# One-pass quantization of x to raised integers, and one GpSimd sum per nested chunk on 62 chunks

## The diff under test

ScalarE quantizes x in one pass: it scales, adds 128 and writes unsigned 16-bit integers; the same bits are then read as float16, where each integer is that multiple of the smallest float16 step. The padding of `q` holds 128 too, and is set to zero before the second convolution. The host hands x with even and odd columns of each row apart. VectorE no longer rounds half an image after the first chunk. GpSimd's two sums of a nested chunk are one instruction on 784 elements, and both even chunks of images 1 to 31 are nested (62 chunks). The core of the diff:

```diff
+RAISED = 128
-NESTED = [(p, c) for p in range(2, B - 1) for c in (0, 2) if c == 2 or p % 4 != 1]
+NESTED = [(p, c) for p in range(1, B) for c in (0, 2)]
...
         def pixels(p, lo, hi):
-            return q[:, p % 2, 1 + lo:1 + hi, :].rearrange("p h (k c) -> p h k c", k=2)[:, :, :, 0:W2]
+            rows = q[:, p % 2, 1 + lo:1 + hi, :].bitcast(U16)
+            return rows.rearrange("p h (k c) -> p h k c", k=2)[:, :, :, 0:W2]
+
+        def pixels_in(p, lo, hi):
+            return ring[:, slot_b(p), lo * W:hi * W].rearrange("p (h k b) -> p h k b", k=2, b=W2)
...
         @block.gpsimd
-            nc.gpsimd.memset(q[:].rearrange("p n h w -> p (n h w)").bitcast(F32), 0.0).then_inc(cleared, 1)
+            nc.gpsimd.memset(q[:].rearrange("p n h w -> p (n h w)").bitcast(U16), RAISED).then_inc(cleared, 1)
...
-                op = nc.gpsimd.tensor_tensor(here[:, 0:2], here[:, 2:4], here[:, 4:5].broadcast_to([P, 2, CN2]), ALU.add)
-                if (p, c) in NESTED:
-                    op = nc.gpsimd.tensor_tensor(here[:, 2:4], here[:, 2:4], here[:, 5:6].broadcast_to([P, 2, CN2]),
-                                                 ALU.add)
-                op.then_inc(summed, 1)
+                rows = 2 if (p, c) in NESTED else 1
+                nc.gpsimd.tensor_tensor(here[:, 0:2 * rows].rearrange("p (r k) n -> p r k n", k=2),
+                                        here[:, 2:4].rearrange("p (r k) n -> p r k n", r=1).broadcast_to([P, rows, 2, CN2]),
+                                        here[:, 4:4 + rows].rearrange("p (r k) n -> p r k n", k=1).broadcast_to([P, rows, 2, CN2]),
+                                        ALU.add).then_inc(summed, 1)
...
-            nc.gpsimd.memset(q[:, :, :, 0:1], 0.0).then_inc(edge_cleared, 1)
+            nc.gpsimd.memset(q[:, :, 0:HP:HP - 1, :], 0.0).then_inc(edge_cleared, 1)
+            nc.gpsimd.memset(q[:, :, 1:1 + H, 0:QP:QP - 1], 0.0).then_inc(edge_cleared, 1)
...
         @block.scalar
-            def scale(p, rows):
-            ...
-            def round_half(p, h):
-            ...
+            def quantize(p, h):
+                lo, hi = HALVES[h]
+                if h == 0 and p >= SLOTS:
+                    act.wait_ge(x_loaded[slot_b(p)], 16 * loads_b(p))
+                if h == 0 and p >= 2:
+                    act.wait_ge(own_done, (p - 1) * CH)
+                nc.scalar.activation(pixels(p, lo, hi), pixels_in(p, lo, hi), ACT.Identity,
+                                     bias=v("raised"), scale=v("x_steps")).then_inc(q_ready, 1)
...
-                    if p == 0:
-                        if c == 2:
-                            round_half(1, 1)
-                        else:
-                            scale(*((1, HALVES[1]), (2, HALVES[0]), None, (2, HALVES[1]))[c])
-                    elif c < 2 and p + 1 < B:
-                        round_half(p + 1, c)
-                    elif c >= 2 and p + 2 < B:
-                        scale(p + 2, HALVES[c - 2])
+                    if p == 0 and c == 0:
+                        quantize(1, 1)
+                    elif p > 0 and c < 2 and p + 1 < B:
+                        quantize(p + 1, c)
...
         @block.vector
             def round_first(k):
                 lo, hi = FIRST[k]
-                here = ring[:, slot_b(0), lo * W:hi * W]
-                if k == 0:
-                    link(nc.vector.tensor_scalar(here, here, v("x_steps"), MAGIC, ALU.mult, ALU.add))
-                else:
-                    dve.wait_ge(scaled, k)
-                here = here.rearrange("p (h b k) -> p h k b", b=W2, k=2)
-                nc.vector.tensor_scalar(pixels(0, lo, hi), here, MAGIC, None,
-                                        ALU.subtract).then_inc(first_ready, 1)
+                nc.vector.tensor_scalar(pixels(0, lo, hi), pixels_in(0, lo, hi), v("x_steps"), float(RAISED),
+                                        ALU.mult, ALU.add).then_inc(first_ready, 1)
...
                 combine(g)
-                if g == 0:
-                    lo, hi = HALVES[0]
-                    dve.wait_ge(scaled, len(FIRST))
-                    nc.vector.tensor_scalar(pixels(1, lo, hi), ...,
-                                            MAGIC, None, ALU.subtract).then_inc(q_ready, 1)
```

More of the change, by code:

```diff
@@ L182, in build_program @@
         names = ("ge_zero", "sign1", "gamma1_abs", "unit", "unit2", "unit_gamma", "var", "var_eps", "root", "r",
-                 "rr", "scale1", "scale2", "minus_mean", "shift1", "shift2", "top", "z_unit", "z_scale", "z_bias", "magic", "minus_magic", "x_part",
+                 "rr", "scale1", "scale2", "minus_mean", "shift1", "shift2", "top", "z_unit", "z_scale", "z_bias", "magic", "raised", "x_part",
                  "z_part", "x_range", "z_range", "x_steps", "above", "sink")
@@ L216, in build_program @@
         rate_ready = sem("rate_ready")
-        scaled = sem("scaled")
         q_ready = sem("q_ready")
@@ L473, in _ @@
             fold(3)
-            pe.wait_ge(edge_cleared, 1)
+            pe.wait_ge(edge_cleared, 2)
             for r in range(B):
@@ L509, in _ @@
                                  scale=w_steps[:, 1:2]).then_inc(w_scaled, 1)
-            def scale(p, rows):
-                lo, hi = rows
-                here = ring[:, slot_b(p), lo * W:hi * W]
-                if lo == 0 and p >= SLOTS:
+            def quantize(p, h):
+                lo, hi = HALVES[h]
+                if h == 0 and p >= SLOTS:
                     act.wait_ge(x_loaded[slot_b(p)], 16 * loads_b(p))
-                nc.scalar.activation(here, here, ACT.Identity, bias=v("magic"), scale=v("x_steps")).then_inc(scaled, 1)
-            def round_half(p, h):
[L519 to L523, removed]
+                if h == 0 and p >= 2:
                     act.wait_ge(own_done, (p - 1) * CH)
-                here = ring[:, slot_b(p), lo * W:hi * W].rearrange("p (h b k) -> p h k b", b=W2, k=2)
-                nc.scalar.activation(pixels(p, lo, hi), here, ACT.Identity,
-                                     bias=v("minus_magic")).then_inc(q_ready, 1)
+                nc.scalar.activation(pixels(p, lo, hi), pixels_in(p, lo, hi), ACT.Identity,
+                                     bias=v("raised"), scale=v("x_steps")).then_inc(q_ready, 1)
             act.wait_ge(cleared, 2)
             act.wait_ge(rate_ready, 1)
-            for rows in FIRST[1:]:
-                scale(0, rows)
-            scale(1, HALVES[0])
+            quantize(1, 0)
             for p in range(B):
@@ L586, in _ @@
             nc.vector.memset(v("magic"), MAGIC)
-            nc.vector.memset(v("minus_magic"), -MAGIC)
+            nc.vector.memset(v("raised"), RAISED)
             nc.vector.memset(part2[:], 1.0)
@@ L678, in unit_steps @@
             def unit_steps(n, gamma, x_rng):
-                held_as = (1.0, SUBNORMAL)[n]
-                return (lambda: nc.vector.tensor_scalar(v("unit"), x_rng, 1.0 / (LEVELS * held_as), None, ALU.mult),
+                return (lambda: nc.vector.tensor_scalar(v("unit"), x_rng, 1.0 / (LEVELS * SUBNORMAL), None, ALU.mult),
                         lambda: nc.vector.tensor_scalar(v("unit"), v("unit"), w_range[:, n:n + 1], 1.0 / LEVELS,
@@ L753, in _ @@
             dve.wait_ge(rate_ready, 1)
+            dve.wait_ge(cleared, 1)
             round_first(0)
@@ L759, in _ @@
                 combine(g)
-                if g == 0:
-                    lo, hi = HALVES[0]
-                    dve.wait_ge(scaled, len(FIRST))
-                    nc.vector.tensor_scalar(pixels(1, lo, hi),
-                                            ring[:, slot_b(1), lo * W:hi * W].rearrange("p (h b k) -> p h k b", b=W2, k=2),
-                                            MAGIC, None, ALU.subtract).then_inc(q_ready, 1)
                 if g > 0:
@@ L848 @@
     x = np.ascontiguousarray(np.asarray(x))
+    x_cols = np.ascontiguousarray(x.reshape(B, P, H, W2, 2).transpose(0, 1, 2, 4, 3).reshape(B, P, H, W))
     w1, w2 = (np.ascontiguousarray(np.asarray(w).transpose(1, 2, 3, 0).reshape(P, 9, P))
@@ L862 @@
         par = np.stack([gamma1, beta1, np.tile(gamma2[own], POS), np.tile(beta2[own], POS)], axis=1)
-        in_maps.append({"x": x, "w1": w1, "w2": w2, "w2_own": np.ascontiguousarray(w2[:, :, own]),
+        in_maps.append({"x": x_cols, "w1": w1, "w2": w2, "w2_own": np.ascontiguousarray(w2[:, :, own]),
                         "gamma1_rows": gamma1_rows, "par": np.ascontiguousarray(par),
```

## The computation

```python
def _quant_ste(x, bits):              # value: 255 levels over the tensor's whole range
    n = float(2 ** (bits - 1) - 1)    # 127
    s = jnp.max(jnp.abs(x)) + 1e-12
    return jnp.round(x / s * n) / n * s
def _qconv(x, w):
    xq = _quant_ste(x, 8)
    wq = _quant_ste(w, 8)
    return conv(xq, wq, padding=1)    # 3 x 3, NCHW
...
identity = x
out = _qconv(x, w1)
out = _bn(out, gamma1, beta1)         # mean and variance over batch and pixels, eps 1e-5
out = relu(out)
out = _qconv(out, w2)
out = _bn(out, gamma2, beta2)
return relu(out + identity)
```

## Baseline

| what | value |
|---|---|
| time, median of 3 runs | 610.42 us |
| time of the profiled execution | 608.47 us |
| its span on the slowest core | 606.7 us |
| busy in the span: TensorE, VectorE, ScalarE, GpSimd | 392.2, 507.5, 364.4, 274.4 us |
| ScalarE scaling pass (L516), 64 instructions | 107.7 us |
| ScalarE rounding pass (L526), 61 instructions | 107.0 us |
| GpSimd first sum (L371), 128 instructions | 134.4 us, 1050 ns each |
| GpSimd second sum (L373), 51 instructions | 55.0 us, 1078 ns each |

### Its profile

One profiled execution on the slowest core, in us unless ns is written; L12 is line 12 of the kernel. 1 busy time (PEld: TensorE's weight loads), 2 busy tenths in 40 slices (PEclk: granted clock), 3 DMA queues, 4 the chain that ended last, 5 costly groups with the idle time before them and its releaser, 6 DMA issues.

```text
span 606.7 us, 10633 instructions; the slowest of 8 cores (602.8 to 606.7 us)
## 1 busy us (share of the span) xinstructions
PE 392.2 (65%) x4196; PEld 292.2 (48%) x4196; DVE 507.5 (84%) x843; ACT 364.4 (60%) x309; POOL 274.4 (45%) x304
## 2 busy tenths in 40 slices
PE   0000000000499999999999999999999398888600
PEld 0000000000167778777787787777877266555400
DVE  1199999778878999999999999999999868776392
ACT  0000000000189999999999999999995267665363
POOL 2000000000058989989899898998987100000000
PEclk9999999999999999999999999999999889999955
DMA  8999999999406999999999980000000399999998
GB/s 249 331 340 341 344 342 342 345 346 335 164 28 203 292 331 314 342 332 337 321 327 327 319 318 41 2 3 1 2 2 1 121 302 334 339 344 335 339 358 303
DMA packets 18193, 153.14 MB, mean 252 GB/s; under 512 B 2144, under 2 KB 3296, under 8 KB 7136
## 3 DMA queue, kind: packets, MB, share of 16 engines
q1 hardware_dynamic: 17280, 151.08, 73.9%
q10 hardware_dynamic: 864, 1.39, 0.8%
HBM read 117.14 MB, written 35.32 MB: 251 GB/s over the span
## 4 chain that ended last, share of the span: by engine, by line
PE 58%; DMA 21%; DVE 14%; ACT 3%; issue 1%; SPq 0%; ACTq 0%; POOL 0%; DVEq 0%
PE psum L461 21%; PE psum L414 16%; DMA ring<-x 10%; DVE ring L632 9%; PE psum L412 8%; PE psum L484 7%; DMA ring<-y_spill 6%; DMA ring<-gamma_rows 4%; PE psum L443 4%; ACT ring L569 2%; PE psum L449 1%; ACT q L560 1%; DVE ring L669 0%; SPq L305 0%; PE psum L393 0%
## 5 line engine op out<-in xcount | busy, mean ns | idle before, releaser
L516 ACT ACTIVATE ring<-ring,numbers 128x1680 f32<-128x1680 f32 (+1 forms) x64 | 107.7, 1686 | 117.9 <-DVE numbers L676 117.9
L371 POOL TENSOR_TENSOR ring<-ring 128x392 f32<-128x392 f32 x128 | 134.4, 1050 | 36.8 <-ACT ring L541 36.5
L461 PE MATMUL psum<-q,w_t 128*128 128x196 f16 x1432 | 147.3, 250 | 0.0
L353 POOL TENSOR_TENSOR ring<-q 128x420 f16<-128x420 f16 (+1 forms) x65 | 59.8, 920 | 163.4 <-DVE q L706 163.4
L719 DVE CUSTOM_DVE_ANT_0 ring<-psum,ring 128x784 f32<-128x784 f32 x128 | 122.6, 958 | 12.8 <-POOL ring L373 8.2
L726 DVE BATCH_NORM_STATS2 ring<-ring 128x6 f32<-128x392 f32 x256 | 131.3, 552 | 0.0
L461 PEld LDWEIGHTS psum<-q,w_t 128*128 128x128 f16 x1432 | 126.3, 96 | 0.4
L632 DVE TENSOR_REDUCE ring<-ring 128x1 f32<-128x3136 f32 x29 | 97.7, 3416 | 11.9 <-DMA ring<-x 11.9
L526 ACT ACTIVATE q<-ring,numbers 128x1456 f16<-128x1456 f32 (+1 forms) x61 | 107.0, 1754 | 0.0
L541 ACT COPY ring<-psum 128x588 f32<-128x588 f32 (+1 forms) x128 | 90.9, 710 | 21.3 <-PE psum L443 11.2
L414 PE MATMUL psum<-q,w_t 128*128 128x392 f16 x308 | 92.3, 340 | 0.0
(11 more groups left out here) (93 smaller groups left out, 342.8 us busy)
## 6 DMA issues: line engine op xcount, KB each, us to landing
ring<-x SPq DMA_DIRECT2D x47, 1568.0 KB, 31.2
y_spill<-ring SPq DMA_DIRECT2D x18, 1568.0 KB, 12.4
ring<-y_spill SPq DMA_DIRECT2D x18, 1568.0 KB, 23.6
out<-ring SPq DMA_DIRECT2D x14, 392.0 KB, 7.6
ring<-x SPq DMA_DIRECT2D x12, 392.0 KB, 24.1
ring<-x_own SPq DMA_DIRECT2D x3, 1568.0 KB, 41.0
ring<-w ACTq DMA_DIRECT2D x2, 576.0 KB, 21.2
ring<-x_own SPq DMA_DIRECT2D x1, 980.0 KB, 37.2
```

The costliest lines, as they stand in the source:

```text
L371: op = nc.gpsimd.tensor_tensor(here[:, 0:2], here[:, 2:4], here[:, 4:5].broadcast_to([P, 2, CN2]), ALU.add)
L461: mm = pe.matmul(bank, w1_t[:, ODD_ROW * row + 5 * k + weight, :], rows(c, row + 2 * k)[:, :, AT_COL[at_col]:AT_COL[at_col] + W2], start=( ...
L516: nc.scalar.activation(here, here, ACT.Identity, bias=v("magic"), scale=v("x_steps")).then_inc(scaled, 1)
```

## On the chip

Run time stayed within half a per cent, down by 0.33%.

The changed kernel takes 608.55 us (median of 9 runs, 607.9 to 609.21); the kernel before, timed beside it, 610.55 us. The ratio is 0.9967, with a 95% interval of 0.9957 to 0.9977: 2.0 us faster, between 1.4 and 2.6.

What follows compares the result with a forecast made beforehand. It took TensorE to bound the first convolution. Nesting 1.9 us, the dropped scaling 0.7 and fewer stalls half a microsecond sum to 3.1 us, giving 607.3 us, with a range of 603.5 to 611.5 us.

Steps and rivals of the forecast that it cites:

- TensorE bounds the stage: First convolution: TensorE busy for all of the 60 us, VectorE, ScalarE and GpSimd close behind at 58.98, 57.76 and 54.26.
- ScalarE's relief counts for nothing by itself: First convolution: the scaling pass, 107.7 us of ScalarE, goes away off the path, with no gain by itself.
- the relief lets GpSimd start its sums earlier: Every second half of an image: copies of the shared parts leave ScalarE earlier, so GpSimd's sums start earlier; no size given.
- Eleven nested chunks: First convolution: a nested chunk takes 2.28 us against 2.45 plain, saving 0.17 us, eleven times, 1.9 us.
- Dropping VectorE's first scaling: Start, between the range and the first products: VectorE's scaling of 0.69 us leaves the path, 0.7 us gained.
- Fewer short stalls of TensorE: First convolution: with ScalarE out of the way, TensorE may stall less, perhaps another half microsecond.
- two GpSimd sums of about 1.05 us become one of 1.9 us: Nested chunks: 62 times 0.2 us saved on GpSimd pays for about all that the eleven added chunks cost it.
- strongest way to the other side: First convolution: long GpSimd instruction delays VectorE's row add 0.1 us per half image, about 614 us; slower by over 0.2%: 0.16.

## Review

### Why the prediction was right in its mechanism and too high in its sum

The main cause of the measured 2.0 us is the nesting of eleven more chunks, because TensorE paces the first convolution. With only the list of nested chunks changed in the kernel before, and x quantized in two passes and GpSimd's sums apart as they were, the kernel was 1.4 us faster (ratio 0.9977, 0.9968 to 0.9986). With everything of the change but the list, it was as fast as before (0.9998, 0.9989 to 1.0007); putting the list in then brings it to the 0.9967 of the changed kernel, 1.9 us.

The prediction was 607.3 us, 3.1 us faster, and 608.55 us was measured. Step by step:

- That TensorE bounds the stage and that ScalarE's relief counts for nothing by itself: right. ScalarE fell from 57.76 to 39.23 us busy of 60, and TensorE stayed at 60. That the relief lets GpSimd start its sums earlier did not show as put. GpSimd's waits for ScalarE's copies fell from 23.3 to 10.2 us in 260 us, but with the relief and the old list they were still 22.9 us, and with the new list alone 13.0 us: most of the fall comes from the list.
- Eleven nested chunks at 0.17 us, 1.9 us: right. An image of plain chunks takes 9.82 us (four times 2.455), one with both even chunks nested 9.45 us; half the difference, 0.185 us, eleven times is 2.0 us.
- Dropping VectorE's first scaling, 0.7 us: right in the trace. From the known range to the first matmul it is 1.28 us on every core, 1.94 before, so 0.66 us. The timed runs don't show it by itself: with everything but the list, which includes it, the kernel gained 0.03 us, and 0.7 us at most.
- Fewer short stalls of TensorE, half a microsecond: mis-sized. The steady part of the kernel before holds one stall of 0.1 us (one image at 9.55 us in place of 9.45), and that is all there was to gain.
- That two GpSimd sums of about 1.05 us become one of 1.9 us, and that this pays for about all of the added work: the size was right (1.856 us), the sum was not. 62 times 0.2 us, 12.4 us, pays for the eleven second sums (11 times 1.08 us, 11.9 us), but not for the eleven column sums as well (0.58 us each, 6.3 us). Nor was the payment needed for the rate. Two sums kept up with TensorE in the kernel before with 62 chunks nested, where GpSimd was busy for 57.26 us of 60. In the changed kernel with the two sums put back, two images lost 0.73 us each, and the gain on before fell to 0.6 us. The prediction gives no reason by which the single sum would escape these two stalls; whether that is more than luck was not tried.
- A term was missing: the end. With a nested chunk next to the last, VectorE's last but one addition waits for that chunk's longer work on GpSimd, and nothing follows that could hide it. The drain, from the last own products to the end of the last `combine`, grew from 2.20 to 2.92 us; with that one chunk plain it is 2.19 us again. The nesting does this, not the merging: with the list alone changed, and two short sums, the drain is 3.06 us.

The 0.7 us lost at the end, and the 0.4 us of stalls that weren't there, are the step from 3.1 to 2.0 us. Start, nesting, stall and drain together make 0.66 + 2.0 + 0.1 - 0.72 = 2.04 us. The profiled executions, one of each kernel, differ by 2.40 us from the known range to the last `combine`; 0.3 us of that is the chance in their first image.

The prediction's strongest way to the other side was that the long GpSimd instruction holds up VectorE's row add by 0.1 us in each of 62 half images, and VectorE then sets the pace at about 614 us. That time doesn't follow from its own figures: 6.2 us more, with 1 us to spare in 60, about 5 us in the stage, leaves about 1 us over the kernel before. The add did grow, from 864 to 992 ns on average, but the long instruction is not the reason: with the list alone changed, and two short sums, it takes 980 ns. VectorE shows 60.00 us busy of 60 in both kernels, and that row is full because its waiting sits inside the add. In the kernel before it waited openly, seven times at `combine`, 7.1 us in 260 us. These waits are gone, and 55 adds at 0.128 us more are 7.0 us. So the wait seems to have moved from `combine` into the add without growing; that the two amounts agree is no proof of it. TensorE didn't see it: the images keep their 9.45 us.

A profiled execution alone would have misled: the one of before took 608.47 us, less than any of its timed runs in the series of 9, above all because its reading of x ended at 164.4 us on the mean of the cores; in the five later ones it ended at 165.9 to 166.2 us, with or without the change.

### What to carry to other kernels

Where one engine is busy without a gap, price a change by what it takes from that engine, and add the start and the end of the stage, where nothing overlaps: here the start gave 0.66 us in the trace and the end took 0.72 us. When every engine shows 90% or more, a test with one part of the change alone tells which of them is the pace; a list of chunks was worth 1.4 us by itself, and taking 100 us off ScalarE, with the single sum, nothing measurable. Even 60.00 us busy of 60 doesn't mark the pace, where the busy time includes waiting. Try the shortest form for the last chunks of a pipeline, even when the long form is faster in the middle: here that took 0.73 us off the drain in the trace, for 0.18 us more on TensorE, a difference too small for the timed runs.

### What the runs showed of the hardware

VectorE's add of two SBUF operands waits for a GpSimd instruction that is under way, and its busy time includes the wait. Timeline rows of the changed kernel, core 7:

```profile
305.74 1.85 POOL L377 TENSOR_TENSOR ring<-ring 128x784 f32<-128x784 f32 x1
...
306.91 1.13 DVE L678 TENSOR_TENSOR u<-q 128x812 f16<-128x812 f16 x1
```

GpSimd's sum ends at 307.59 us and the add at 308.04 us, 0.45 us later. From 200 to 460 us all 55 such adds of the changed kernel began during a GpSimd sum, and each ended 0.44 or 0.45 us after it, whether it took 730 or 1145 ns. In the kernel before, nine began with no GpSimd instruction under way, and took 512 to 561 ns; the others took up to 1135 ns. VectorE's statistics, which read one operand, took 552 and 551 ns each in the two kernels. The Trainium skill, on the page "SBUF — State Buffer", section "Who interferes with whom", says that a VectorE instruction with two SBUF inputs contends with a GpSimd instruction that reads SBUF, and that whichever issues first has the ports that the two share for its whole length. The trace agrees, with the 0.45 us above, and with the product of two single numbers that took 0.14 us in the changed kernel and 0.55 us beside a GpSimd column sum when the two sums were put back.

Float16 numbers far below the normal range, which the raised integers are, cost nothing extra here: GpSimd's column sums took 919 ns on 420 elements before and after, 577 ns on 224, and TensorE's matmuls of 392 columns 338 ns in both.

GpSimd's clearing of `q` took 2.90 us as 3364 float32 elements and 5.70 us as 6728 16-bit ones over the same bytes: it goes by elements, not by bytes. It lies at the start of the kernel, where nothing waits for it.

The first products of the convolution run at half pace on all cores, for a time that differs: in the changed kernel matmuls of 392 columns come 0.32 us apart until 171.0 us on core 3 and until 173.0 us on core 1 (2.9 and 4.5 us after the first), then 0.17 us apart, while the granted clock reads 1.00 throughout. Over all kernels and cores of this study the first image, from its first own products to those of the next image, takes between 10.65 and 12.09 us for that, with or without the change, and this is the chance in TensorE's stretch. What decides it was not tried.
